# A selective scan whose drives are all made by TensorE from turned du and diagonals of B

## What was changed

All 16 drives of a channel group are now products on TensorE: with the turned du as weights and the diagonal matrix of B for 128 tokens as the moving operand, eight products of 128x128 give one unit's drive in PSUM. ScalarE and VectorE make the diagonals (16 states x 8 tiles) once per batch; those of two states lie in buffers that the front fills, those of seven where the residual rows lay in SBUF, the rest in a buffer of their own. D * x is a product with the diagonal of D, which opens the sum of each group. Decay, state and weighted state share one slot of a ring of five, each overwriting the one before. The bf16 parts of B and C go away; the front turns B by transposition instead and stores only C. The residual rows are loaded again in pairs of tiles for the addition, stored, and all loaded back near the end of the scan.

```diff
-SCAN_POOL, SCAN_ACT = (4, 12), (1, 3, 5, 7, 9, 11, 13, 15)
-SCAN_DVE = [s for s in range(NST) if s not in SCAN_POOL and s not in SCAN_ACT]
+EARLY_DIAGS = 2
...
+            def turn_b(c):
+                pe.wait_ge(xd_copied, c + 1)
+                bank_free("b", c, 0)
+                for i in range(TC):
+                    mm = pe.transpose(PS[:, bank_of("b", c, 0), i * NBC:(i + 1) * NBC], xd[0:NBC, c % 2, i * P:(i + 1) * P],
+                                      ident[0:NBC, 0:NBC])
+                mm.then_inc(bT_psum, 1)
...
+            def take_b(c):
+                act.wait_ge(bT_psum, c + 1)
+                turned = PS[:, bank_of("b", c, 0), 0:TC * NBC].rearrange("p (i r) -> p i r", i=TC)
+                act.activation(early.bT[:, c * TC:(c + 1) * TC, :], turned[:, :, 0:NST], ACT.Copy).then_inc(bT_made, 1)
...
-            def split_bc(c):
-                at = slice(c * CH, (c + 1) * CH)
-                bc = xd[0:NBC, c % 2, :]
...
+RING = 5
+DIAG_DVE_FIRST = (3, 5, 7, 9, 11, 13, 15)
+DIAG_DVE = (2, 5, 8, 11, 14)
+IN_X = 7
...
-        LAG = 3
+        LAG = 2
...
         @block.tensor
         def _(pe):
...
+            def drive(u):
+
+                b, m, s = u // (MT * NST), u // NST % MT, u % NST
                 G = b * MT + m
+                if u >= 2:
+                    pe.wait_ge(scanned, u - 1)
+                if s == 0:
+                    pe.wait_ge(duT_made, HALVES * (G + 1))
+                if m == 0:
+                    if s in plan.by_act[b]:
+                        pe.wait_ge(diag_act, plan.act_count(b, s))
+                    else:
+                        pe.wait_ge(diag_dve, plan.dve_count(b, s))
+                for t in range(TPB):
+                    half, i = divmod(t, TPB // HALVES)
+                    mm = pe.matmul(PS[:, drives(s) + half, i * P:(i + 1) * P], duT[G % 2][:, t, :], diag(s)[:, t, :],
+                                   start=True, stop=True)
+                mm.then_inc(driven, 1)
...
-            def turn_scaled(b, m, s, u):
-                pe.wait_ge(scanned, u - 1)
-                for half in range(HALVES):
-                    pe.wait_ge(scaled_made, HALVES * (NA * (b * MT + m) + by_act(s)) + half + 1)
-                    for i in range(TPB // HALVES):
-                        mm = pe.transpose(PS[:, (s % 2) * HALVES + half, i * P:(i + 1) * P],
-                                          scaled[:, half * TPB // HALVES + i, :], ident[:, :])
-                    mm.then_inc(act_bu, 1)
...
+            def skip_term(G):
+
+                if G == 0:
+                    pe.wait_ge(d_made, MT)
+                else:
+                    pe.wait_ge(yz_done, G)
+                pe.wait_ge(xc_in, 16 * (G + 1))
                 for i in range(HALVES):
-                    mm = pe.matmul(PS[:, (s % 2) * HALVES + i, :], pick[:, BY_DVE.index(s), :],
-                                   bc_parts[:, bass.ds(b * SEQ + i * BANK, BANK)], start=True, stop=True)
-                mm.then_inc(b_psum, 1)
...
+                    mm = pe.matmul(PS[:, YB + i, :], d_diag[:, G % MT, :], xc[:, i * BANK:(i + 1) * BANK],
+                                   start=True, stop=False, skip_group_check=True)
+                mm.then_inc(xc_used, 1)
+
+            def sum_states(u):
+                s = u % NST
+                if s == 0:
+                    skip_term(u // NST)
+                pe.wait_ge(weighed, u + 1)
                 for i in range(HALVES):
-                    mm = pe.matmul(PS[:, YB + i, :], ident[:, :], hC[:, u % NHC, i * BANK:(i + 1) * BANK],
-                                   start=s == 0, stop=s == NST - 1, skip_group_check=True)
+                    mm = pe.matmul(PS[:, YB + i, :], ident[:, :], ring[:, u % RING, i * BANK:(i + 1) * BANK],
+                                   start=False, stop=s == NST - 1, skip_group_check=True)
                 mm.then_inc(summed, 1)
...
+            drive(0)
+            for u, b, m, s in units():
+                if u + 1 < UNITS:
+                    drive(u + 1)
+                if u >= LAG:
+                    sum_states(u - LAG)
+                if s in (TURN, TURN + 1) and u // NST + 1 < BATCH * MT:
+                    turn_du(u // NST + 1, s - TURN)
+                if b and slot_of_batch(u) in OUT_AT:
+                    out_proj(b - 1, OUT_AT[slot_of_batch(u)])
...
         @block.scalar
         def _(act):
...
+            def decay(u):
+                G, s = divmod(u, NST)
+                if u >= RING:
+                    act.wait_ge(summed, u - RING + 1)
+                if s == 0:
+                    act.wait_ge(dt_in[G % 2], 16 * (G // 2 + 1))
+                act.activation(ring[:, u % RING, :], dt[G % 2][:, :], ACT.Exp, scale=a_neg[:, G % MT, s:s + 1]).then_inc(decayed, 1)
...
+                op = act.activation(diag(s)[:, t, :], ident[:, :], ACT.Copy, scale=bT[:, b * TPB + t, s:s + 1])
...
         @block.vector
         def _(dve):
-            def times_b(b, m, s):
-                if not by_dve(s):
-                    return
-                dve.wait_ge(b_psum, dve_units(b, m, s) + 1)
-                if s == 0:
-                    dve.wait_ge(dt_in[m % 2], 32 * (2 * b + m // 2 + 1))
-                dve.tensor_tensor(pair_of(s), du[m % 2][:, :], pair_of(s), ALU.mult).then_inc(dve_bu, 1)
...
+            def scan(u):
+                dve.wait_ge(decayed, u + 1)
+                dve.wait_ge(driven, u + 1)
+                drive = PS[:, drives(u % NST):drives(u % NST) + HALVES, :].rearrange("p a n -> p (a n)")
+                own = ring[:, u % RING, :]
+                dve.tensor_tensor_scan(own, own, drive, 0.0, ALU.mult, ALU.add).then_inc(scanned, 1)
...
+                dve.tensor_tensor(yz[:, m, :], PS[:, YB:YB + HALVES, :].rearrange("p a n -> p (a n)"), zs[:, :],
+                                  ALU.mult).then_inc(yz_done, 1)
...
         @block.gpsimd
         def _(pool):
...
+            for u, b, m, s in units():
+                pool.wait_ge(scanned, u + 1)
                 if m == 0:
-                    pool.wait_ge(b_in[i], 16 * (b + 1))
...
+                    pool.wait_ge(c_in[s], 16 * (b + 1))
+                own = ring[:, u % RING, :]
+                pool.tensor_tensor(own, own, c_all[:, s, :], ALU.mult).then_inc(weighed, 1)
```

More of the change, by code:

```diff
@@ L171, in norm_front @@
             PLACES += [("t", q + 1, pair) for pair in range(2) if head(q + 1)]
-            PLACES += [("z", q, m) for m in range(MT) if head(q)]
+            PLACES += [("z", q, m) for m in range(2) if head(q)]
+            PLACES += [("b", q - 1, 0)] if mid(q) else []
+            PLACES += [("z", q, m) for m in range(2, MT) if head(q)]
         def bank_of(kind, q, m):
@@ L324, in _ @@
                         in_proj("z", q, m)
[L325 to L331, removed]
+            pe.wait_ge(early.du_in, 16)
             pe.wait_ge(z_done, MT * NCH)
             pe.wait_ge(xd_copied, NCH)
+            pe.wait_ge(bT_made, NCH)
             for half in range(HALVES):
@@ L434, in _ @@
                         silu_conv(q, m)
[L435 to L439, removed]
+            act.wait_ge(bT_made, HB)
+            for state in range(EARLY_DIAGS):
+                for t in range(TPB):
+                    op = act.activation(early.diag[:, state, t, :], ident[:, :], ACT.Copy, scale=early.bT[:, t, state:state + 1])
+                op.then_inc(early.diag_act, 1)
             for half in range(HALVES):
@@ L560, in _ @@
                     chain(q + 2)
[L561 to L569, removed]
             c = NCH - 1
+            scan_loads.wait(dve)
             dve.wait_ge(out_dt, 16 * c)
@@ L729, in last_early, with units, slot_of_batch, drives @@
             return 5 + 2 * i
-        block = ctx.enter_context(nc.Block())
-        def groups(eng, group):
+        def units():
             for b in range(BATCH):
                 for m in range(MT):
[L737 to L748, removed]
-        def by_act(s):
-            return ACT_S.index(s) if s in ACT_S else None
-        def by_dve(s):
-            return s not in POOL_S and s not in ACT_S
-        def dve_units(b, m, s):
-            return (b * MT + m) * NV + sum(by_dve(x) for x in range(s))
-        def pair_of(s):
-            return PS[:, (s % 2) * HALVES:(s % 2 + 1) * HALVES, :].rearrange("p a n -> p (a n)")
+                    for s in range(NST):
+                        yield (b * MT + m) * NST + s, b, m, s
+        def slot_of_batch(u):
+            return u % (MT * NST)
+        def drives(s):
+            return (s % 2) * HALVES
+        block = ctx.enter_context(nc.Block())
         @block.sync
         def _(sp):
-            def store_x(b):
-                at = slice(b * TPB, (b + 1) * TPB)
-                sp.wait_ge(out_added, TPB * (b + 1))
-                sp.dma_start(x_rows[b * SEQ:(b + 1) * SEQ, :].rearrange("(t p) c -> p t c", p=P), X[:, at, :]).then_inc(x_out, 16)
             def store_xn(k):
@@ L802, in group @@
```

(182 more changed lines are left out.)

366 lines of the change are left out of this document (120 added, 246 removed).

## What the kernel has to compute

```python
x = silu(acc + conv_b)
x_dbl = x @ x_proj_w
dt_low, Bm, Cm = jnp.split(x_dbl, [DT_RANK, DT_RANK + D_STATE], axis=-1)
dt = softplus(dt_low @ dt_proj_w + dt_bias)
A = -jnp.exp(A_log)

def step(h, inp):
    u_t, dt_t, B_t, C_t = inp
    dA = jnp.exp(dt_t[:, :, None] * A)
    dBu = dt_t[:, :, None] * B_t[:, None, :] * u_t[:, :, None]
    h = dA * h + dBu
    y_t = jnp.einsum('bdn,bn->bd', h, C_t)
    return (h, y_t)
...
y = y + D_param * x
y = y * silu(z)
return y @ out_proj_w
```

## The kernel as it stood

| what | before |
|---|---|
| time, median of 3 runs (range) | 2522.69 us (2521.8 to 2523.89) |
| span of the profiled execution | 2519.8 us, mean granted TensorE clock 0.948 |
| TensorE (PE) busy | 2231.9 us, 89% |
| VectorE (DVE) busy | 1775.4 us, 70% |
| ScalarE (ACT) busy | 1327.1 us, 53% |
| GpSimd (POOL) busy | 1379.7 us, 55% |
| GpSimd product of state and C | 256 of 2416 ns |
| VectorE scan, decay from SBUF | 224 of 2275 ns |
| TensorE sum of states | 1024 passes, 486.5 us busy |

### Profiler output for the unedited kernel

The page is one execution under the profiler, slowest core; times in us unless marked ns, Lnnn a source line. Parts: engine busy times, 40 slices in busy tenths (PEclk is TensorE's granted clock), DMA queues, the critical chain, the costliest instruction groups (busy, mean ns, idle before and its releaser), DMA issues. The chain is left out here.

```text
span 2519.8 us, 34697 instructions
## 1 busy us (share of the span) xinstructions
PE 2231.9 (89%) x11166; PEld 1307.0 (52%) x11167; DVE 1775.4 (70%) x2696; ACT 1327.1 (53%) x2550; POOL 1379.7 (55%) x1040
## 2 busy tenths in 40 slices
PE   8894888988988989499995699999998569999998
PEld 3342444544544545399993434434444336666666
DVE  7998999999999999655556888989895751111100
ACT  5777887787787786322223536666665211111110
POOL 1545999899899896277765413333333123334332
PEclk9997999999999999699997879999999779999999
DMA  5457346025025022644447623333321603333322
GB/s 167 151 188 252 101 141 200 17 84 200 18 84 201 17 67 68 212 72 71 72 62 161 132 54 80 74 78 69 78 53 57 202 27 83 69 70 71 74 51 26
DMA packets 160819, 248.95 MB, mean 99 GB/s; under 512 B 33233, under 2 KB 105745, under 8 KB 160530
## 3 DMA queue, kind: packets, MB, share of 16 engines
q1 hardware_dynamic: 131394, 208.02, 27.0%
q0 software_dynamic: 29280, 39.11, 9.5%
HBM read 161.08 MB, written 90.57 MB: 100 GB/s over the span
## 5 line engine op out<-in xcount | busy, mean ns | idle before, releaser
L1266 POOL TENSOR_TENSOR scan_hC<-scan_h,scan_c_all 128x1024 f32<-128x1024 f32 x256 | 612.4, 2416 | 65.6 <-DVE scan_h L1121 64.6
L1121 DVE TENSOR_TENSOR_SCAN scan_h<-scan_dA,banks 128x1024 f32<-128x1024 f32 x224 | 504.6, 2275 | 21.9 <-ACT scan_dA L1043 13.3
L896 PE MATMUL banks<-scan_hC,all_ident 128*128 128x512 f32 x1024 | 486.5, 599 | 26.4 <-DVE scan_xc L1128 26.4
L2397 ACT ACTIVATE attn_pt<-banks 128x1024 f32<-128x1024 f32 (+3 forms) x384 | 290.9, 811 | 169.3 <-PE banks L2345 167.4
L1036 ACT ACTIVATE scan_scaled<-mamba_duT,mamba_bT 128x128 f32<-128x128 f32 x1024 | 311.9, 387 | 21.9 <-PE banks L873 21.5
L2288 POOL TENSOR_SCALAR_AFFINE_SELECT attn_pt<-attn_pt 128x256 f32<-128x256 f32 x256 | 102.6, 407 | 330.0 <-ACT attn_pt L2397 326.5
L896 PEld LDWEIGHTS banks<-scan_hC,all_ident 128*128 128x128 f32 x1024 | 185.1, 191 | 179.4 <-issue 129.2
L3133 DVE TENSOR_TENSOR ffn_y<-banks,ffn_gates 128x512 f32<-128x512 f32 x31 | 21.5, 692 | 328.5 <-PE banks L2872 321.7
L3184 POOL DMA_INDIRECT out<-ffn_y,ffn_ids x64 | 105.3, 1645 | 268.5 <-DVE ffn_y L3133 257.3
L2419 DVE TENSOR_REDUCE attn_m_lo<-banks 128x1 f32<-128x512 f32 (+3 forms) x368 | 225.2, 655 | 27.8 <-PE banks L2310 21.9
L2310 PE MATMUL banks<-attn_K,attn_Q 96*128 96x512 bf16 (+3 forms) x768 | 233.1, 341 | 6.6 <-DVE attn_mask L2409 6.0
(11 more groups left out here) (350 smaller groups left out, 3830.1 us busy)
## 6 DMA issues: line engine op xcount, KB each, us to landing
scan_c_all<-scratch_bc SPq DMA_DIRECT2D x64, 512.0 KB, 5.5
ffn_w<-in_e_w SPq DMA_DIRECT2D x16, 1024.0 KB, 5.3
attn_Q<-scratch_q SPq DMA_DIRECT2D x96, 128.0 KB, 4.0
scratch_x<-front_xc SPq DMA_DIRECT2D x8, 1024.0 KB, 5.7
scratch_z<-front_zs SPq DMA_DIRECT2D x8, 1024.0 KB, 7.6
scan_xc<-scratch_x SPq DMA_DIRECT2D x16, 512.0 KB, 3.7
scan_zs<-scratch_z SPq DMA_DIRECT2D x16, 512.0 KB, 4.6
scratch_o<-attn_ot SPq DMA_DIRECT2D x16, 512.0 KB
```

Of the source, the lines that this page charges most:

```text
L896: mm = pe.matmul(PS[:, YB + i, :], ident[:, :], hC[:, u % NHC, i * BANK:(i + 1) * BANK], start=s == 0, stop=s == NST - 1, skip_group_check ...
L1121: dve.tensor_tensor_scan(h[:, u % NH, :], decay, drive, 0.0, ALU.mult, ALU.add).then_inc(scanned, 1)
L1266: pool.tensor_tensor(hC[:, u % NHC, :], h[:, u % NH, :], c_all[:, s, :], ALU.mult).then_inc(hC_done, 1)
L2397: act.activation(pt[:, at % 4, 2 * pair:2 * pair + 2, 0:width], PS[:, ST + 2 * pair:ST + 2 * pair + 2, 0:width], ACT.Exp, scale=HD ** -0.5 ...
```

## On the chip

The edit cost 8.8% of the run time.

The kernel after takes 2742.76 us (median of 4 runs, 2741.62 to 2747.24) against 2522.76 us before: a ratio of 1.088, with a 95% interval of 1.0864 to 1.0895. It is 220 us slower.

A forecast was written before the change was run, and what follows sets the result against it. TensorE was taken to bound the scan stage: 947 us of drives and sums plus 27, 49 and 15 us make 1038 us, 288 more than before, with perhaps 10 us back in the front. Predicted 2788 us, range 2745 to 2830.

The forecast's parts named there:

- TensorE becomes the bound, and drive and sum add up on it: Scan stage: drive and sum run in order on TensorE, 3.70 us a unit, 947 us for 256 units.
- Adding a unit's weighted state to y (the sum) costs 1.72 us: Scan stage, TensorE: four passes of 512 columns per unit, spaced 0.43 us, take 1.72 us.
- The drive costs 1.98 us a unit: Scan stage, TensorE: eight float32 products of 128x128, sixteen passes at 0.124 us each, take 1.98 us per unit.
- The output projection costs 49 us: TensorE work counted in the stage: 192 passes at 0.257 us each add 49 us.
- The turned du costs some 15 us: TensorE work counted in the stage: turning du adds some 15 us.
- The D term (D times x, now on TensorE) costs 27 us: Scan stage, TensorE: the D term adds 16 x 1.72 = 27 us.
- The front stage gives back 10 us: Front: VectorE loses work on the B and C rows, worth perhaps 10 us, TensorE being nearly as full there.
- Reloading the residual rows hides behind the last units: End of the scan stage: loading the residual rows again is hidden behind the last units.
- About 30 us less if the passes pack closely: TensorE's passes in the stage: some 30 us less if they pack as closely as their columns allow.
- The other side, GpSimd's product sets the unit and the kernel ends near 2400 us: Scan stage: drive passes hide beside the sums, stage about 640 us, kernel near 2400 us; faster was given 3%.

## Review

### Why the direction was right and the time missed

The main cause of the 220 us is TensorE's time for the new drives. In the kernel after, one unit (one of the 256 tiles of a channel group and a state) is sixteen float32 passes of 128 columns for the drive (1.79 us) and four of 512 columns for the sum (1.72 us), 3.51 us back to back; TensorE is busy 978 of the 980 us of the scan stage. With all its other work the stage takes 3.83 us a unit, where it took 2.93 us before. With the drives made by transpositions, one pass instead of two per product, B left out and every wait kept, the kernel took 2523.4 us instead of 2742.8, as much as before the change; with half of the states changed so, 2635.7 us.

Point by point:

- *TensorE becomes the bound, and drive and sum add up on it.* Right. It had 71 us of idle time in the stage and got 299 us of work more; 230 us came out.
- *Adding a unit's weighted state to y (the sum) costs 1.72 us.* Right: 1.72 us from the sum's start to the next drive's.
- *The drive costs 1.98 us a unit.* This is the step that failed. It came from the expert stage, 130.1 us of busy time over 1053 passes, 0.124 us each. Busy time over count is not the spacing: a single pass is recorded with 0.275 us, the next starts long before it ends, and each burst holds this extra length once. In the scan sixteen passes last 1.95 us, so their spacing is (1.95 - 0.275) / 15 = 0.112 us; the drive occupies 1.79 us, since the next burst starts 0.16 us before the record of the drive ends. The error is 256 x 0.19 = 49 us. The forecast did this correction for the 512-column passes, and not for the 128-column ones, although the expert stage of the kernel before gives it too: in the burst below the spacing is (1.73 - 0.277) / 13 = 0.112 us.

```profile
1201.54 1.73 PE L1578 MATMUL banks<-ffn_xgT,ffn_w_own 128*128 128x128 f32 x14
```

- *The output projection costs 49 us.* The same slip: six passes of 256 columns take 1.29 us until the next burst starts (499.76 to 501.05 us), 0.215 us each, and 192 of them are 41 us.
- *The turned du costs some 15 us.* The forecast gave no row for this. In the scan it is 120 passes of 128 columns, 13 us at their spacing.
- *The D term (D times x, now on TensorE) costs 27 us.* About right: without it the kernel took 2720.9 us, 22 less, and the stage 23.4 less; a delay of 0.28 us at the turns of a channel group, 15 in all, took the other 4.
- *The front stage gives back 10 us.* It gave 5.2. From 100 to 200 us VectorE fell from 95.17 to 82.22 us busy, and TensorE rose from 93.64 to 94.91; that TensorE held the front back is argued from this and not tested.
- *Reloading the residual rows hides behind the last units.* Nothing speaks against it: from the last scan to the copy that opens the expert layer's routing it took 32.3 us, against 35.2 before.
- *About 30 us less if the passes pack closely.* The forecast named this and took only part of it: 2522.7 + 288 - 10 is 2801 us, and it said 2788. More than the whole of it was due: 58 us, of which 49 for the drive, 8 for the projection and 2 for the turned du. With spacings, the sum is 256 x 3.51 + 27 + 41 + 13 = 980 us in place of 1038, beside a measured stage of 980.2; the few us of 24 early passes of the last projection and of what hangs over at the stage's two ends are not in it. So 2745 us, the lower end of the range, was 2 us too high.
- *The other side, GpSimd's product sets the unit and the kernel ends near 2400 us.* It didn't happen, but the figure was a fair one for the other engines: with one-pass drives and half of the sum left out the kernel took 2403.6 us, with VectorE and GpSimd each busy 95% and TensorE 90%.

The rival cause is that the ring (decay, state and weighted state in one buffer, each over the one before) and its waits slow the stage. It fell with the two runs of one-pass drives in all states, with the full and with half the sum: all waits were kept, and the stage shrank from 980 to 765 and 647 us.

The Trainium skill, page "TensorE: Matmul & The Clock Gate", section "LDWEIGHTS (loading the stationary operand)", has a weight load take its columns divided by 1.2 GHz, which for 128 columns would be an estimate of 0.107 us. The trace agrees closely in the step, though one load is recorded with 0.19 us: the sixteen of a drive take 1.86 us in all, so they follow each other at (1.86 - 0.19) / 15 = 0.111 us.

```profile
702.19 1.86 PEld L883 LDWEIGHTS banks<-scan_diag,scan_duT 128*128 128x128 f32 x16
702.30 1.95 PE L883 MATMUL banks<-scan_diag,scan_duT 128*128 128x128 f32 x16
```

The passes, one for each load, keep that step; whether the loads or the passes set it, no run here separates. By this price the drive is 16 x 0.107 = 1.71 us, an estimate below the measured 1.79.

### What to carry to other kernels

Price TensorE work by the distance between the starts of consecutive instructions, not by busy time over count: the two differ by a tenth for passes of 128 columns, which over 4096 passes was 50 us here. Before moving work onto an engine, add up what it already does in that stage: here TensorE was 90% busy while VectorE, busy 96%, looked like the bound, so only 70 us of room were there for 300 us of passes, however much the others gained. And work taken off the bounding engine pays only if its new place is not in a chain that this engine waits for: with D times x back on VectorE, 27 us of passes left TensorE, and it waited 16 times 1.3 us for VectorE at the turn of a channel group (2744.6 us, against 2742.8).

### What the runs showed of the hardware

- A float32 product of 128x128 is two passes and a transposition of the same size one, as the trace records them: sixteen passes took 1.79 us of TensorE's time, and the eight of the one-pass drive 0.87 us, with a weight load for each pass. The granted clock was 1.00, the 2.4 GHz level, over the 980 us of the stage, with TensorE busy 978 of them, and also where the drives were transpositions.
- The passes of 512, 256 and 128 columns stood 0.43, 0.215 and 0.112 us apart in float32: the time per column is the same for the first two, and about 4% more for the last.
- The scan of 128x1024 took 2.28 us both into a tile of its own and over its decay, and GpSimd's product 2.42 us before and 2.43 us in place (means over the span).
